# Local-similarity rounds with normalised forms and gated sum on ScalarE, and an image sort in one round with four compact buffers

## The edit

In the local-similarity rounds VectorE still takes the moments and refines the reciprocal root, but the three full passes that write normalised planes become ScalarE `Identity` activations with scale (the rate) and bias (minus mean times rate). The sum of the normalised plane comes out of the first of them as `accum_out`. The gated sum x + g * norm(x) becomes one ScalarE pass with scale 1 + rate * g and a bias; the moments of its result are not measured but derived: the same mean, and the old variance times the square of the scale. ScalarE's copy of the next plane into `xt`, and the stores of x3 and xpad, move later in the round.

The four rounds of the image sort become one round. Instead of two buffers used in both directions there are four (bp, bq for the first axis, br, bs for the second); the next planes are loaded and copied into bp while the second axis of the planes before is sorted; the last level of the first axis and the first level of the second are split in halves around a turned copy in halves; the convolution of tile 0 is one run of 7 chunks through the last three sets of planes instead of three separate runs.

```diff
--- before.py
+++ after.py
@@ -543,9 +545,9 @@
                 if taps and n >= 3:
                     sp.wait_ge(a_g, BEFORE[n] + 1)
                     s_load(sp, k, n)
-                if end is not None and n == 8:
+                if end is not None and n == 10:
                     end_out()
-                if end is not None and n == 10:
+                if end is not None and n == 11:
                     xp_out()
             if more:
                 if start is not None:
@@ -580,13 +582,20 @@
                 self.link(nc.vector.bn_aggr(small[:, 0:2], stats[:, :, :].rearrange("p a b -> p (a b)")))
                 nc.vector.tensor_scalar_add(small[:, 2:3], small[:, 1:2], EPS_GN).then_inc(a_sqi, 1)
 
-            def normalise(self, dst, x):
+            def root(self):
 
                 self.norms += 1
                 self.dve.wait_ge(a_sqo, self.norms)
                 self.link(nc.vector.reciprocal(small[:, 4:5], small[:, 3:4]))
                 newton(self.link, small[:, 4:5], small[:, 2:3], small[:, 5:6])
-                return nc.vector.tensor_scalar(dst, img3(x), small[:, 0:1], small[:, 4:5], ALU.subtract, ALU.mult)
+
+            def turned_off(self, out_, mean, rate):
+
+                return nc.vector.scalar_tensor_tensor(out=out_, in0=mean, scalar=-1.0, in1=rate, op0=ALU.mult, op1=ALU.mult)
+
+        em, ev, er = small[:, 32:33], small[:, 33:34], small[:, 36:37]
+        eb, e_s, e_b, e_q, e_p = (small[:, 37 + i:38 + i] for i in range(5))
+        n_r, n_b = small[:, 48:49], small[:, 49:50]
 
         def a_end_vector(chain, o, n):
 
@@ -594,22 +603,26 @@
             if n == 0:
                 chain.moments(x)
             if n == 1:
-                link(chain.normalise(xi[o], x))
+                chain.root()
+                link(nc.vector.tensor_copy(small[:, 32:37], small[:, 0:5]))
+                chain.turned_off(eb, em, er).then_inc(a_one, 1)
             if n == 2:
-                link(nc.vector.tensor_reduce(small[:, 10:11], xi[o], AX.XY, ALU.add))
+                dve.wait_ge(a_xi, 1)
                 link(nc.vector.tensor_scalar(small[:, 11:12], small[:, 10:11], 0.0, 2.0 / N, ALU.is_ge, ALU.mult))
                 nc.vector.tensor_scalar_add(small[:, 12:13], small[:, 11:12], -1.0 / N).then_inc(a_yv, 1)
             if n == 5:
                 dve.wait_ge(a_e, 1)
+                dve.wait_ge(a_one, 1)
                 link(nc.vector.tensor_scalar_add(small[:, 14:15], small[:, 13:14], 1.0))
                 link(nc.vector.reciprocal(small[:, 15:16], small[:, 14:15]))
-                nc.vector.scalar_tensor_tensor(out=img3(x), in0=xi[o], scalar=small[:, 15:16], in1=img3(x),
-                                               op0=ALU.mult, op1=ALU.add).then_inc(a_x3, 1)
-                dve.wait_ge(a_x3, 1)
+                link(nc.vector.tensor_scalar(e_s, er, small[:, 15:16], 1.0, ALU.mult, ALU.add))
+                nc.vector.tensor_tensor(e_b, eb, small[:, 15:16], ALU.mult).then_inc(a_two, 1)
             if n == 6:
-                chain.moments(x)
+                link(nc.vector.tensor_tensor(e_q, e_s, e_s, ALU.mult))
+                nc.vector.tensor_scalar(small[:, 2:3], e_q, ev, EPS_GN, ALU.mult, ALU.add).then_inc(a_sqi, 1)
             if n == 7:
-                chain.normalise(xpi, x).then_inc(a_xp, 1)
+                chain.root()
+                chain.turned_off(e_p, em, small[:, 4:5]).then_inc(a_out, 1)
 
         def a_start_vector(chain, o, n):
 
@@ -640,7 +653,11 @@
             if n == 4:
                 chain.moments(rnc)
             if n == 5:
-                chain.normalise(xi[o], rnc).then_inc(a_norm, 1)
+                chain.root()
+                link(nc.vector.tensor_copy(n_r, small[:, 4:5]))
+                chain.turned_off(n_b, small[:, 0:1], small[:, 4:5]).then_inc(a_in, 1)
+                dve.wait_ge(a_in, 1)
+            if n == 8:
                 dve.wait_ge(a_norm, 1)
             if n == 9:
                 dve.wait_ge(a_nrm, 1)
@@ -723,21 +740,29 @@
             act.wait_ge(a_sst, 16 * 2 * NJ)
 
         def a_round_scalar(act, k, ends, starts):
+            x = xt[1 - k]
             if ends:
                 a_root_scalar(act, 1)
+                act.wait_ge(a_one, 1)
+                nc.scalar.activation(sim, x, ACT.Identity, scale=er, bias=eb, accum_out=small[:, 10:11]).then_inc(a_xi, 1)
                 act.wait_ge(a_yc, 1)
                 nc.scalar.activation(small[:, 13:14], gatep, ACT.Exp, scale=-1.0).then_inc(a_e, 1)
             if starts:
                 a_root_scalar(act, 2 if ends else 1)
+                act.wait_ge(a_in, 1)
+                nc.scalar.activation(xi[1 - k], img3(rnc), ACT.Identity, scale=n_r, bias=n_b).then_inc(a_norm, 1)
                 act.wait_ge(a_norm, 1)
+                if ends:
+                    act.wait_ge(a_xi, 1)
                 nc.scalar.activation(img3(sim), xi[1 - k], ACT.Square).then_inc(a_sq, 1)
             if ends:
                 a_root_scalar(act, 3 if starts else 2)
+                act.wait_ge(a_two, 1)
+                nc.scalar.activation(x, x, ACT.Identity, scale=e_s, bias=e_b).then_inc(a_x3, 1)
+                act.wait_ge(a_x3, 1)
+                act.wait_ge(a_out, 1)
+                nc.scalar.activation(xpi, img3(x), ACT.Identity, scale=small[:, 4:5], bias=e_p).then_inc(a_xp, 1)
             if starts:
-                if ends:
-                    act.wait_ge(a_st3, 16)
-                    act.wait_ge(a_xp, 1)
-                nc.scalar.activation(xt[1 - k], rnc, ACT.Copy).then_inc(a_xc, 1)
                 act.wait_ge(a_n2, 1)
                 nc.scalar.activation(n2, n2p, ACT.Copy).then_inc(a_n2e, 1)
                 act.wait_ge(a_n2e, 1)
@@ -745,6 +770,10 @@
                 act.wait_ge(a_tp, 1)
                 for v, p in ((nrt, turnp[0]), (ntt, turnp[1])):
                     nc.scalar.activation(v, p, ACT.Copy).then_inc(a_rt, 1)
+                if ends:
+                    act.wait_ge(a_st3, 16)
+                    act.wait_ge(a_xp, 1)
+                nc.scalar.activation(x, rnc, ACT.Copy).then_inc(a_xc, 1)
                 rn_scalar(act, k)
                 sim_scalar(act, k)
             end_round(act, "act")
@@ -844,54 +873,54 @@
 
         early.close()
         b_in, b_out, b_mst = sem("b_in"), sem("b_out"), [sem(f"b_mst{i}") for i in range(4)]
+        b_first, b_mid = sem("b_first"), sem("b_mid")
         b_cp, b_mk, b_hi, b_xp = sem("b_cp"), sem("b_mk"), sem("b_hi"), sem("b_xp")
 
-        b_sems = [*b_mst, b_cp, b_mk, b_hi, b_xp]
+        b_sems = [*b_mst, b_in, b_first, b_mid, b_cp, b_mk, b_hi, b_xp]
         st = [0]
-        bin_ = take(st, XPN)
         bx = take(st, XPN)
+        bp, bq, bs = (take(st, N) for _ in range(3))
+        assert st[0] <= NWD * N
+        st = [2 * NWD * N]
+        br, bin_ = take(st, N), take(st, XPN)
+        assert st[0] <= B_END
         bini, bxi = (v[:, 0:WP * WP].rearrange("p (h w) -> p h w", w=WP)[:, R3:R3 + H, R3:R3 + W] for v in (bin_, bx))
-        bk = [take(st, N), take(st, N)]
+        HALF = H // 2
         SI = len(IMG_NET)
 
         def turned(v):
             return v.rearrange("p (h w) -> p w h", w=W)
 
-        def b_load(sp, u, dst, loaded):
-            for b in range(UB):
+        def b_load(sp, u, dst, loaded, images=range(UB)):
+            for b in images:
                 sp.dma_start(dst[CS * b:CS * b + CS, :], xpad_u[u, b, 0:CS]).then_inc(loaded, 16)
 
-        def b_begin(sp):
-
-            b_load(sp, 0, bin_, b_in)
-            b_load(sp, 0, bx, b_out)
-
-        def b_sync(sp, u, beside, more):
+        def b_sync(sp, conv):
             count = [0] * 4
-            for d in range(2):
-                for s, (at, _, n) in enumerate(IMG_NET):
-                    q = d * SI + s
+            for u in range(U):
+                for i in range(2 * SI):
+                    d, s = divmod(i, SI)
+                    at, _, n = IMG_NET[s]
+                    q = 2 * SI * u + i
                     sp.wait_ge(b_mk, q + 1)
-                    sp.dma_start(img_masks[2 * u + d, :, at * W:(at + n) * W], masks[:, q % 4, 0:n * W]).then_inc(b_mst[q % 4], 16)
+                    sp.dma_start(img_masks[2 * u + d, :, at * W:(at + n) * W],
+                                 masks[:, q % 4, 0:n * W]).then_inc(b_mst[q % 4], 16)
                     count[q % 4] += 1
-                    if q == 2:
-                        sp.wait_ge(b_out, 16 * UB)
-                    if q % 3 == 2:
-                        next(beside, None)
-                    if q == 5 and more is not None:
-                        sp.wait_ge(b_cp, 1)
-                        sp.sem_clear(b_in)
-                        b_load(sp, more, bin_, b_in)
-            sp.wait_ge(b_xp, 1)
-            sp.sem_clear(b_out)
-            for b in range(UB):
-                sp.dma_start(xpad_u[u, b, 0:CS], bx[CS * b:CS * b + CS, :]).then_inc(b_out, 16)
-            for _ in beside:
+                    if u == 1 and i == 2:
```

(181 more changed lines are left out.)

## The computation

```python
x = x + _L0_conv_ref(_gn(x), W)      # 2-D DCT, kept in bands
x = x + _L1_conv_ref(_gn(x), spatial_weight)
x = x + _L2_conv_ref(_gn(x), w)
x = x + _L3_conv_ref(_gn(x), ...)

def _gn(v):                          # mean and variance of each plane
    return (v - m) / sqrt(s + 1e-5)

def _L1_conv_ref(x, spatial_weight): # local similarity, 5 x 5 patches
    dot = einsum('bchw,bckhw->bkhw', x, patches)
    sim = dot / maximum(norm_x[:, None] * norm_p, EPS)
    weight = (sim + 1.0) * 0.5 * spatial_weight
    return einsum('bckhw,bkhw->bchw', patches, weight)

def _L2_conv_ref(x, w):              # a gate for each channel
    x1 = ifft2(phase of fft2(x)).real
    y = mean(x1, axis=(2, 3))        # hangs on the sign of the plane's sum
    g = sigmoid(conv1d(y, w))
    return x * g

def _L3_conv_ref(x, ...):
    xh = x[:, :16]                   # half of the channels
    idx_h = argsort(xh, axis=-2); xs = take_along_axis(xh, idx_h)
    idx_w = argsort(xs, axis=-1); xs = take_along_axis(xs, idx_w)
    x = concatenate([xs, x[:, 16:]])
    # depthwise convolutions and 1x1 convolutions, a sort of v over all 3136
    # places, attention of two kinds in sorted order, then both sorts undone
```

## The kernel as it stood

| what | before |
|---|---|
| median of 3 runs | 14668.06 us |
| the profiled execution | 14668.92 us |
| its span in the profile | 14667.1 us |
| VectorE (DVE) busy | 13553.5 us, 92% |
| TensorE (PE) busy | 6666.8 us, 45% |
| ScalarE (ACT) busy | 7056.6 us, 48% |
| local-similarity rounds, by the trace | about 400 to 1900 us |
| image sort, by the trace | about 1935 to 2755 us |

### One profiled run, no edit

One profiled execution on the slowest core, in us unless ns is written; L12 is line 12 of the kernel. 1 busy time (PEld: TensorE's weight loads), 2 busy tenths in 40 slices (PEclk: granted clock), 3 DMA queues, 4 the chain that ended last, 5 costly groups with the idle time before them and its releaser, 6 DMA issues. The chain is left out here.

```text
span 14667.1 us, 122865 instructions
## 1 busy us (share of the span) xinstructions
PE 6666.8 (45%) x42108; PEld 2740.9 (19%) x42108; DVE 13553.5 (92%) x10505; ACT 7056.6 (48%) x6343; POOL 5884.3 (40%) x3844
## 2 busy tenths in 40 slices
PE   4888826660027437426625714814833014433310
PEld 2444412220012112112112211201211002111100
DVE  4888878999999999999999999999999999989978
ACT  0000023455665665565575565566566555444543
POOL 0000000266666666666666666666666630000000
PEclk9999968885569668758857857956966557666655
DMA  1555532200001001001001000100100011221232
GB/s 46 140 139 147 147 84 63 58 28 12 12 12 46 17 12 41 22 12 36 27 12 36 28 12 31 32 12 26 37 12 12 34 33 50 90 66 56 79 76 67
DMA packets 342597, 696.90 MB, mean 48 GB/s; under 512 B 71006, under 2 KB 275007, under 8 KB 331127
## 3 DMA queue, kind: packets, MB, share of 16 engines
q1 hardware_dynamic: 337398, 673.49, 16.9%
q10 hardware_dynamic: 4544, 15.26, 0.4%
HBM read 479.77 MB, written 208.74 MB: 47 GB/s over the span
## 5 line engine op out<-in xcount | busy, mean ns | idle before, releaser
L1215 DVE COPY_PREDICATED arena<-psum,arena 128x2048 f32<-128x2048 uint32 (+22 forms) x2464 | 4033.8, 1705 | 80.3 <-ACT psum L1172 79.1
L1224 DVE COPY_PREDICATED arena<-psum,arena 128x2048 f32<-128x2048 uint32 (+22 forms) x2464 | 3988.0, 1686 | 1.1
L1020 PE MATMUL psum<-arena,wt 128*32 128x448 f32 x31360 | 3173.5, 566 | 1201.4 <-DMA arena<-xpad 695.8
L1137 POOL TENSOR_TENSOR arena<-arena 128x512 int32<-128x512 int32 (+23 forms) x1280 | 2038.4, 1594 | 3011.1 <-DVE arena L1204 3006.0
L1123 POOL TENSOR_TENSOR arena<-arena 128x512 bf16<-128x512 f32 (+23 forms) x1280 | 1932.5, 1511 | 3034.0 <-SPq L270 2833.4
L1160 ACT ACTIVATE arena<-arena 128x2048 f32<-128x2048 f32 (+23 forms) x1280 | 3032.4, 2372 | 69.4 <-DVE arena L1224 36.4
L1180 ACT ACTIVATE masks<-psum 128x512 fp8e4<-128x512 f32 (+25 forms) x1256 | 917.6, 731 | 3450.0 <-DVE arena L1224 3448.0
L1129 POOL TENSOR_TENSOR arena<-arena 128x512 int32<-128x512 int32 (+23 forms) x1280 | 1970.8, 1541 | 0.0
L1020 PEld LDWEIGHTS psum<-arena,wt 128*32 128x32 f32 x31360 | 1040.1, 114 | 3337.4 <-issue 2278.9
L1434 PE MATMUL psum<-ident,arena 128*112 128x128 f32 x896 | 196.9, 385 | 2402.7 <-ACT arena L1353 1850.5
L1204 DVE TENSOR_TENSOR arena<-arena 128x512 f32<-128x512 f32 (+23 forms) x1280 | 1174.6, 920 | 99.6 <-POOL arena L1129 99.1
(11 more groups left out here) (132 smaller groups left out, 7640.7 us busy)
## 6 DMA issues: line engine op xcount, KB each, us to landing
arena<-xpad SPq DMA_DIRECT2D x896, 108.5 KB, 2.4
arena<-simd SPq DMA_DIRECT2D x416, 210.0 KB, 4.2
arena<-simd SPq DMA_DIRECT2D x416, 196.0 KB, 4.2
xpad<-arena SPq DMA_DIRECT2D x8, 1924.0 KB, 8.1
arena<-in_x SPq DMA_DIRECT2D x8, 1568.0 KB, 7.9
x3d<-arena SPq DMA_DIRECT2D x8, 1568.0 KB, 5.2
prodd<-arena SPq DMA_DIRECT2D x8, 1568.0 KB, 5.5
arena<-prodd SPq DMA_DIRECT2D x8, 1568.0 KB, 13.9
```

What stands on the lines that cost most here:

```text
L1020: last = nc.tensor.matmul(psum[C * b:C * b + C, n % C_BANKS, 0:CROWS * W], wt[:, g, C * w:C * w + C], cx[i % 2][b][:, y0:y0 + CROWS, x0:x0 ...
L1137: last = nc.gpsimd.tensor_tensor(hi, packed_view(stmp, here, piece, 1), lo, ALU.subtract)
L1215: last = nc.vector.copy_predicated(lo, wide_mask(q, k, piece, here), hi)
L1224: last = nc.vector.copy_predicated(hi, wide_mask(q, k, piece, here), packed_view(ptmp, here, piece, NP))
```

## On the chip

Change in run time: -1.2%.

The changed kernel takes 14488.82 us (median of 4 runs, 14481.45 to 14492.52) against 14668.12 us for the kernel before on the same chip: 179.3 us less, ratio 0.9877 with a 95% interval of 0.986 to 0.9894. The forecast was 14490 us.

The account below looks back on a forecast made before the run. In both stretches TensorE or the chain between VectorE and ScalarE was taken to set the pace. 14668 us less 85 for the local-similarity rounds and 93 for the image sort gave 14490 us, range 14430 to 14570.

Parts of the forecast that it names:

- 85 us for the rounds: Local-similarity rounds: VectorE loses net 115 us of work, of which some 85 us become time over the stage.
- 93 us for the sort: Image sort: about 30 of 127 us of VectorE waits stay; minus 97, less a few us for split levels.
- 12 of about 16 us: Full local-similarity round: 12 of 16 us gained, as TensorE's own pace holds once VectorE, behind in steps 0 to 7, is ahead.
- ScalarE had room: Local-similarity rounds: ScalarE has room for its new passes; no size given.
- 30 us of VectorE's waits of 127 us: Image sort: VectorE waited 111.5 us for ScalarE and 15.5 us for mask stores; about 30 us should be left.
- The step that failed: Old image sort: VectorE's 111.5 us wait for ScalarE put down to round-start loads and copies, turned copy, and blocked convolution evictions.
- The fear: Late norms at step 15 and convolution stalls in the sort give back 230 us, 14720 us; chance of slower 0.03.

## Looking back

### Why the prediction was right, and where one step was not

**The main cause.** The change is two savings, each of which stands without the other. The new rounds with the old sort took 14585.33 us against 14668.28 us, 83.0 us less; the new sort with the old rounds took 14562.83 us, 105.5 us less; together they took 179.3 us off. The first comes from work taken off VectorE in the part of a round where TensorE waits for it. The second comes from three round ends, the first load and the turned copies, at which VectorE had nothing to do. The forecast was 14490 us, from 85 us for the rounds and 93 us for the sort. That it lies 1.2 us from the 14488.82 us measured is partly luck: the two savings measured alone add to 188.5 us, and single runs of one kernel differ by up to 18 us.

**Rounds: forecast 85 us, measured 83.** The forecast took 12 of about 16 us of removed VectorE work for each full round, because TensorE would take the pace over once VectorE was no longer behind. The stretch that holds the removed work, from the last read of one round to the read of the first half of the sums in the next, shows the same: in the six full rounds it took 108.3 to 112.8 us before the change and 97.7 to 97.8 us after it, 12.3 us less on average, or 74 us, and 6.5 us less in the round behind them. From the first read to the last the rounds took 1454.0 to 1457.4 us in three kernels with the old rounds and 1375.4 to 1379.9 us in three with the new ones. That it matters where the work lies is shown by two kernels with 47.7 us of added VectorE passes in seven rounds: with the passes in steps 2 and 6 the kernel took 14509.01 us, with the same passes in steps 24 and 25 it took 14479.3 us, no more than the changed kernel's 14488.82 us. A guess that about all of the early passes would be paid (35 to 50 us) was too high: 20 us over the changed kernel, 30 over the late passes. With the early passes in, each of the six full rounds was 4.2 to 5.9 us longer up to its first read, for 6.8 us of added work.

How the rounds got there was not in the forecast in full. TensorE's waits for VectorE's weighted forms fell by 51 us only, yet the last read came 75 us earlier. Most of the rest stands in TensorE's own busy time. Its groups over the rounds, before and then after the change (330 to 1883 and 331 to 1808 us):

```profile
L760 PE MATMUL psum<-arena 128*128 128x392 f32 x1664 | 667.2, 549 | 225.2 <-DVE arena L676 205.0 <-DVE arena L686 17.4 <-ACT arena L742 2.5
L764 PE MATMUL psum<-arena 128*128 128x392 f32 x1536 | 542.8, 495 | 0.0
```

```profile
L789 PE MATMUL psum<-arena 128*128 128x392 f32 x1664 | 646.7, 535 | 176.4 <-DVE arena L693 154.5 <-DVE arena L703 17.4 <-ACT arena L767 2.5
L793 PE MATMUL psum<-arena 128*128 128x392 f32 x1536 | 542.1, 494 | 0.0
```

The same 1664 matmuls, first in their steps and so right behind a wait, take 20.5 us less; the second ones take what they took. TensorE's timeline early in a full round, before the change:

```profile
924.75 5.60 PE L760 MATMUL psum<-arena 128*128 128x392 f32 x8 [11.01 <-DVE arena L676]
930.14 2.90 PE L764 MATMUL psum<-arena 128*128 128x392 f32 x8
...
960.22 4.59 PE L760 MATMUL psum<-arena 128*128 128x392 f32 x8 [2.08 <-DVE arena L676]
...
970.26 4.60 PE L760 MATMUL psum<-arena 128*128 128x392 f32 x8 [2.82 <-DVE arena L676]
```

Eight matmuls take 2.90 us at 2.4 GHz and 5.60 us behind a wait of 11.01 us, which is the 1.2 GHz level; behind the waits of 2.08 and 2.82 us they take 4.6 us. The granted clock in these two places, 956 to 966 and 966 to 976 us, was 0.83, and in the same part of a round after the change, 730 to 760 us, 1.00:

```profile
956.00:966.00 10.00, 7.92 (x20) 4.18 (x19) 9.69 (x13) 0.20 (x1) 0.00 (x0) 0.83 0.51 149
966.00:976.00 10.00, 7.18 (x17) 3.66 (x16) 9.90 (x13) 3.08 (x2) 0.00 (x0) 0.83 0.59 188
```

```profile
750.00:760.00 10.00, 10.00 (x32) 5.63 (x31) 8.76 (x13) 9.86 (x5) 0.00 (x0) 1.00 0.78 186
```

So of the 75 us about 51 are waits and about 20 shorter matmuls right behind a wait. That all of the 20 us are the clock is an inference from these places, as the matmuls were not counted one by one. The Trainium skill, page "TensorE: Matmul & The Clock Gate", section "What's actually happening", has the same two levels and says that the level granted follows how busy TensorE has been recently. The trace agrees in these places: the slow matmuls stand behind waits, with the granted clock at 0.83.

**ScalarE had room, as forecast.** It took about 94 us of new passes over the whole planes (24.5 + 24.0 + 23.9 + 21.2), and the longest wait of VectorE for one of them was 3.2 us. By the Trainium skill, page "ScalarE: Activation LUTs", section "Table sets: the hidden batching unit", identity and copy stand in every set of function tables, so an Identity pass between a root and an exponential needs no further load of one; the trace agrees, with 16 table loads of 1283 ns over these rounds, as many as before.

**Sort: forecast 93 us, measured 105.5 with the sort alone, and 96.5 on top of the new rounds** (14585.33 less 14488.82). The forecast left 30 us of VectorE's waits of 127 us. On top of the new rounds 19.2 + 8.7 + 4.4 = 32.3 us are left, with the old rounds 11.7 + 9.4 + 4.2 = 25.3 us. The difference is the wait before the first mask: the load is now issued ahead of the last round, and the wait fell from 29.2 us to 11.1 us with the sort alone and to 18.5 us in the whole change. Of the 105.5 us, 4.4 us stand ahead of the last read by the trace, where the kernel is the old one, and are not the sort's.

**The step that failed** is a part of the reason given for the 111.5 us that VectorE waited for ScalarE in the old sort: loads and copies at a round's start, the turned copy, and ScalarE blocked at evictions of the convolution. The last of the three was not there. With the convolution left out of the sort rounds of the kernel before, VectorE still waited 109.8 us for ScalarE, and the kernel took 14657.03 us against 14666.45 us, a ratio of 0.9992 whose interval holds 1. The rows of the kernel before would have told it: over 1890 to 2772 us ScalarE waited for the convolution's sums 0.9 us.

```profile
ACT arena L916 <- DMA arena<-xpad: 29.0, 1, 29.0
ACT arena L916 <- SPq L270: 27.6, 3, 10.0
...
ACT arena L1036 <- PE psum L1020: 0.9, 2, 0.7
```

And the eight waits can be told one by one. A turned copy, and a round end with its copy out, the meeting of the engines and the copy in, on the timeline of the kernel before (ScalarE and VectorE):

```profile
2029.92 5.99 ACT L921 ACTIVATE arena<-arena 128x3136 f32<-128x3136 f32 x1 [4.66 <-DVE arena L961]
2035.93 1.79 DVE L956 TENSOR_TENSOR masks<-arena 128x1568 uint8<-128x1568 f32 x1 [6.05 <-ACTq L934]
...
2125.34 5.98 ACT L940 ACTIVATE arena<-arena 128x3136 f32<-128x3136 f32 x1 [4.66 <-DVE arena L961]
2141.08 2.89 ACT L916 ACTIVATE arena<-arena 128x3136 f32<-128x3136 f32 x1 [9.76 <-SPq L270]
2143.99 1.79 DVE L956 TENSOR_TENSOR masks<-arena 128x1568 uint8<-128x1568 f32 x1 [18.69 <-ACTq L934]
...
2247.46 1.79 DVE L956 TENSOR_TENSOR masks<-arena 128x1568 uint8<-128x1568 f32 x1 [6.60 <-ACTq L934]
...
2355.74 1.79 DVE L956 TENSOR_TENSOR masks<-arena 128x1568 uint8<-128x1568 f32 x1 [18.89 <-ACTq L934]
```

The eight are one wait of 29.2 us before the first mask, four of 6.05 to 6.61 us at turned copies (25.8 us), and three round ends of 18.7 to 18.9 us (56.5 us). In the sort stretch of the whole change, 86.3 us were gained: 55.9 us at the three round ends, where three waits of 0.2 us are left; 21.4 us at the turned copies (25.8 against 4.4 us; with the turned copy made whole again the stretch grew by 19.4 us); 6.8 us of mask stores; and 4.0 us at the end of the sort, where the long sort no longer waits for the last store. Taken off are 2.3 us of more VectorE work, which makes 85.8 us. The end of the sort on ScalarE, before and then after:

```profile
2771.96 3.62 ACT L1160 ACTIVATE arena<-arena 128x4096 f32<-128x4096 f32 x1 [14.02 <-SPq L270]
```

```profile
2589.89 3.62 ACT L1248 ACTIVATE arena<-arena 128x4096 f32<-128x4096 f32 x1 [10.05 <-SPq L271]
```

The round ends were not undone by themselves: that their 56 us belong to the four buffers, the load ahead and the missing meeting together is read from the trace, and what each of the three is worth stays open.

**What could have made the kernel slower did not come.** The fear was that the later copy and stores in ScalarE's order make the norms late, and that the convolution's evictions, now in one stream on ScalarE, stall the sort. VectorE's waits for ScalarE's norms (L664) are 11.0 us over the rounds and were 4.8 us, a small price; in the new sort ScalarE waits for the convolution's sums 1.0 us.

### What to carry to other kernels

Where two engines are about equally busy and each waits for the other, ask in which part of the round each is behind. Here about 12 of 16 us of work taken off the engine that was behind were gained, and 6.8 us a round added where it waits anyway cost nothing that could be measured. A wait is explained by what the engine named was waiting for itself: look at that engine's own waits before a cause is written down. A round end at which all engines met cost VectorE 19 us, the chain of copy out, meeting and copy in; four buffers, a load ahead and no meeting together removed it.

### What the runs showed of the hardware that was not expected

Waits of 2.08 and 2.82 us in front of TensorE, with busy matmuls between them, were followed by eight matmuls in 4.6 us and not 2.9 us, at a granted clock of 0.83. A turned copy of 128 x 3136 f32 on ScalarE took 5.98 to 6.54 us, against 2.89 us for a copy that keeps the order of the columns, and halves of it took 3.1 to 3.4 us each. ScalarE's sum of a whole plane as a by-product of the pass cost 187 ns in an instruction of its own, where VectorE's reduction took 3.41 us.
